# A selective-scan and attention kernel on one core: where the batch statistics are made, how the weights arrive, and in what order the work is issued

**Profile.** One profiled execution on the slowest core, in us unless ns is written; L12 is line 12 of the kernel. 1 busy time (PEld: TensorE's weight loads), 2 busy tenths in 40 slices (PEclk: granted clock), 3 DMA queues, 4 the chain that ended last, 5 costly groups with the idle time before them and its releaser, 6 DMA issues.

```text
span 3046.4 us, 38192 instructions
## 1 busy us (share of the span) xinstructions
PE 2263.8 (74%) x7366; PEld 760.1 (25%) x7366; DVE 2776.1 (91%) x2561; ACT 2479.1 (81%) x3870; POOL 2677.4 (88%) x711
## 2 busy tenths in 40 slices
PE   0567777877778877777877777787777778787766
PEld 0112222222222222222222222222222222222222
DVE  5489999999989999899999999899998999999973
ACT  0477777898978988788887999789897988888857
POOL 0299999999998999799998999989998999999961
PEclk9888888899989999899998999899998999889877
DMA  7345444555455455455554555554554555545530
GB/s 177 101 165 171 167 162 159 167 174 177 161 174 169 161 170 181 141 173 181 181 167 158 177 171 166 173 168 157 175 175 150 174 182 181 170 154 181 176 103 24
DMA packets 158674, 494.41 MB, mean 162 GB/s; under 512 B 23048, under 2 KB 23920, under 8 KB 141072
## 3 DMA queue, kind: packets, MB, share of 16 engines
q1 hardware_dynamic: 158416, 491.65, 49.7%
HBM read 399.68 MB, written 91.88 MB: 161 GB/s over the span
## 4 chain that ended last, share of the span: by engine, by line
issue 29%; POOL 23%; DVE 22%; PE 11%; ACT 9%; DMA 2%; DVEq 1%; SPq 1%; ACTq 1%; POOLq 1%
DVE R L878 14%; POOL D L538 13%; POOL R L544 10%; PE Y L1077 4%; PE Y L1082 4%; ACT DA L669 3%; DVE D L864 2%; PE G L1038 2%; ACT L637 2%; ACT z L636 1%; DVE yv L894 1%; DMA R<-in_x 1%; DVE dl L887 1%; DVE th L912 1%; DVE bst L849 1%
## 5 line engine op out<-in xcount | busy, mean ns | idle before, releaser
L878 DVE TENSOR_TENSOR_SCAN R<-DA,R,D 128x512 f32<-128x512 f32 x1344 | 1646.0, 1265 | 54.7 <-ACT DA L669 48.2
L544 POOL TENSOR_TENSOR R<-R,Cs 128x2048 f32<-128x2048 f32 x384 | 1593.4, 4169 | 104.4 <-DVE R L878 104.3
L669 ACT ACTIVATE DA<-ds,A 128x512 f32<-128x512 f32 x1536 | 1041.5, 684 | 231.5 <-DVE R L878 215.8
L538 POOL TENSOR_TENSOR D<-us,Bs 128x2048 f32<-128x2048 f32 x192 | 872.6, 4545 | 55.2 <-DVE R L878 41.2
L1077 PE MATMUL Y<-R,sumsel 128*32 128x512 f32 x3072 | 480.5, 688 | 247.3 <-DVE yv L894 113.0
L1053 PE MATMUL G<-un,wcv 96*128 96x512 f32 x1024 | 490.7, 612 | 51.1 <-ACT un L615 34.5
L864 DVE TENSOR_TENSOR D<-us,PB 128x2048 f32<-128x2048 f32 x192 | 433.8, 2259 | 10.7 <-DMA us<-lo_d 10.7
L1053 PEld LDWEIGHTS G<-un,wcv 96*128 96x128 f32 x1024 | 188.0, 193 | 347.4 <-issue 267.2
L531 POOL TENSOR_TENSOR du<-dl,u 128x1024 f32<-128x1024 f32 x64 | 150.3, 2349 | 119.6 <-DVE dl L887 119.5
L878 DVE TENSOR_TENSOR_SCAN R<-DA,D 128x512 f32<-128x512 f32 x192 | 224.1, 1206 | 17.2 <-ACT DA L669 10.1
L1082 PE MATMUL Y<-u,wd 128*128 128x512 f32 x256 | 196.9, 862 | 0.0
(11 more groups left out here) (138 smaller groups left out, 2970.9 us busy)
## 6 DMA issues: line engine op xcount, KB each, us to landing
Bs<-bc_d SPq DMA_DIRECT2D x128, 512.0 KB, 4.0
us<-lo_d SPq DMA_DIRECT2D x64, 1024.0 KB, 5.2
ds<-lo_d SPq DMA_DIRECT2D x64, 1024.0 KB, 6.4
Cs<-bc_d SPq DMA_DIRECT2D x128, 512.0 KB, 4.6
us<-hi_d SPq DMA_DIRECT2D x64, 512.0 KB, 5.0
ds<-hi_d SPq DMA_DIRECT2D x64, 512.0 KB, 5.4
lo_d<-du SPq DMA_DIRECT2D x64, 256.0 KB, 2.3
lo_d<-dl SPq DMA_DIRECT2D x64, 256.0 KB, 2.3
```

The lines of the kernel that those rows point to most:

```text
L538: nc.gpsimd.tensor_tensor(shaped(D[:, s % NDBU, :, :], s), low(us, s) if s in LOWS else high(us), of_states(Bs, s), ALU.mult).then_inc(dbu ...
L544: nc.gpsimd.tensor_tensor(shaped(R[:, s, :, 0:T], s), shaped(R[:, s, :, 1:S], s), of_states(Cs, s), ALU.mult).then_inc(hc_done.sem, 1)
L669: nc.scalar.activation(DA[j % NDA][:, :], ds[:, i, :], ACT.Exp, scale=A[:, j:j + 1]).then_inc(exp_done.sem, 1)
L878: nc.vector.tensor_tensor_scan(R[:, s, q, 1:S], DA[j % NDA][:, :], D[:, s % NDBU, q, :], before, ALU.mult, ALU.add).then_inc(scanned.sem, 1)
```

**Starting point.**

| before | value |
|---|---|
| median of 3 runs | 3055.31 us (3047.42 to 3055.8) |
| profiled execution, its own time | 3048.22 us |
| span of the profile | 3046.4 us |
| busy share of the span: VectorE, GpSimd, ScalarE, TensorE | 91%, 88%, 81%, 74% |
| the same from 600 to 2200 us | 96%, 94%, 87%, 78% |
| first scan starts, last scan ends | 132.17, 2941.3 us |
| VectorE's waits for the four products of the fold, seven batches | 29.8 us (15.9, 4.4, 4.6, 4.9) |
| granted TensorE clock, mean | 0.902 |

**Computes.**

```python
def _gn(v, G=32, eps=1e-5):
    g = v.reshape(B_, G, C_ // G, H_, W_)
    m = jnp.mean(g, axis=(2, 3, 4), keepdims=True)
    s = jnp.var(g, axis=(2, 3, 4), keepdims=True)
    return ((g - m) / jnp.sqrt(s + eps)).reshape(v.shape)
...
def step(h, inp):
    dA_t, dBu_t, C_t = inp
    h = dA_t * h + dBu_t
    y = jnp.einsum('ben,bn->be', h, C_t)
    return (h, y)
...
x = x + _L0_conv_ref(_gn(x), ...)
t = _to_tokens(x)
t = t + _L1_attn_ref(_ln_t(t), ...)
t = t + _L1_ffn_ref(_ln_t(t), ...)
x = _from_tokens(t, x)
```

**Patch.**

- Statistics: VectorE reduces batches 0 and 1 only, batch 1 at the start of iteration 0. The chunks of batches 2 to 7 are loaded once more, eleven iterations ahead, and ScalarE makes mean and squared deviation of each with two activations that accumulate; once a batch VectorE aggregates, and two groups of small matmuls and activations give scale and shift.
- Weights: one array for those kept, one for those used once, and the convolution weights, in place of 33 transfers; the zeros of `wx` and `dtw` come with the array.
- The fold's four matmuls and evictions stand at four places in the order of iterations g (products 1 and 2) and g+1 (3 and 4).
- Attention and feed-forward run one chunk later (g-10, g-11); `x1s` and `ths` hold all batches, so that stores into them wait for no load. The order of all engines' programs is new, and with it which PSUM bank (G0 to G3) holds what.

```diff
@@ -20,9 +20,10 @@
 LEAD = 2
 
 
-IN = 10
-AHEAD = 3
-ON = 2
+IN = 12
+ROUNDS = 5
+AHEAD = 2
+ON = 4
...
-            sp_eng.wait_ge(w_clear, 3)
-            for dst, src in weights:
-                sp_eng.dma_start(dst, src).then_inc(w_in, 16)
-
-            for b in range(B):
-                if b >= 2:
-                    sp_eng.wait_ge(gx_used, b - 1)
-                sp_eng.dma_start(gx[b % 2], I["x"][b].rearrange("c (k t) -> c k t", t=T)).then_inc(gx_in[b % 2], 16)
+            xb = [I["x"][n].rearrange("c (k t) -> c k t", t=T) for n in range(2)]
+            half = CH // 2
+            sp_eng.dma_start(gx[0][:, 0:half, :], xb[0][:, 0:half, :]).then_inc(gx_in[0], 16)
+            sp_eng.dma_start(gx[0][:, half:CH, :], xb[0][:, half:CH, :]).then_inc(gx_in[1], 16)
+            sp_eng.dma_start(kept_w[:, :], I["kept"]).then_inc(w_in, 16)
+            sp_eng.dma_start(stage[:, 1024:1024 + I["once"].shape[1]], I["once"]).then_inc(once_in, 16)
+            sp_eng.dma_start(cwb, I["conv_w"].partition_broadcast(C)).then_inc(cwb_in, 16)
...
+            def load_stats(k):
+                sp_eng.wait_ge(gn_dev.sem, gn_dev.at(k - 1))
+                own_wait(sp_eng)
+                t = place(k) * T
+                sp_eng.dma_start(xg[:, :], I["x"][batch(k), :, t:t + T]).then_inc(s_in, 16)
+
...
-                    if there(k - CH):
-                        sp_eng.wait_ge(x1_in, kept(k - CH))
+                    own_wait(sp_eng)
                     t = place(k) * T
-                    sp_eng.dma_start(x1s[:, t:t + T], x1[:, :]).then_inc(x1_out, 16)
+                    sp_eng.dma_start(x1s[batch(k), :, t:t + T], x1[:, :]).then_inc(x1_out, 16)
...
             def iteration(g):
                 if there(g):
-                    spread_delta(g, 1)
-                if there(g + 1):
-                    spill_bc(g + 1)
-                if early(g - 9):
-                    load_x1(g - 9)
-                if there(g - 1):
-                    load_post(g - 1)
+                    load_c(g, 0)
+                if there(g + 2):
+                    load_front(g + 2)
+                if early(g - 12):
+                    store(g - 12)
                 if there(g - 2):
                     keep_th(g - 2)
-                if early(g - 9):
-                    load_th(g - 9)
+                if there(g):
+                    spread_delta(g, 1)
+                if early(g - 10):
+                    load_x1(g - 10)
+                    load_th(g - 10)
+                if there(g - 1):
+                    load_post(g - 1)
                 if there(g):
                     load_c(g, 1)
                 if there(g + 1):
+                    spill_bc(g + 1)
+                if ahead(g + 11):
+                    load_stats(g + 11)
+                if there(g + 1):
+                    spill(g + 1, 0)
...
                 if known(g) and g == LAST + 1:
                     load_late()
...
-            pool.wait_ge(w_ready, 1)
-            pool.wait_ge(gx_used, B)
...
                     product(g, 0)
-                if early(g - 10):
-                    result(g - 10)
-                if there(g):
                     inputs(g, 4)
                 if there(g + 1):
                     delta_u(g + 1)
                 if there(g):
                     product(g, 1)
+                if early(g - 11):
+                    result(g - 11)
+                if there(g):
+                    inputs(g, 5)
                     product(g, 2)
-                    inputs(g, 5)
...
-            act.wait_ge(g_dist, 1)
-            nc.scalar.activation(gt[:, 0, :], G0[0:C, 0:B], ACT.Square).then_inc(g_sq, 1)
-            act.wait_ge(g_var, 1)
-            act.wait_ge(w_ready, 1)
-            nc.scalar.activation(gt[:, 2, :], G1[0:C, 0:B], ACT.Ln, bias=epsn[0:C, :]).then_inc(g_ln, 1)
-            act.wait_ge(g_ln, 1)
-            nc.scalar.activation(gsc[:, :], gt[:, 2, :], ACT.Exp, scale=-0.5).then_inc(g_scale, 1)
-            act.wait_ge(g_shift, 1)
-            act.wait_ge(g_scale, 1)
             act.wait_ge(w_act, 2)
-
-            def set_batch(b):
-                nc.scalar.copy(cgs[:, 0:1], gsc[:, bass.ds(b, 1)])
-                nc.scalar.copy(cgs[:, 1:2], gsh[:, bass.ds(b, 1)]).then_inc(gset.sem, 1)
-                act.wait_ge(gset.sem, gset.at(b))
+            act.wait_ge(w_conv, 1)
+
+            def chunk_mean(k):
+                act.wait_ge(s_in, count(k, 16, 16 - 16 * 2 * CH))
+                if place(k) == 0:
+                    act.wait_ge(gn_aggr.sem, gn_aggr.at(k - CH))
+                i, j = place(k) // 2, 3 * (place(k) % 2)
+                nc.scalar.activation(xg[:, :], xg[:, :], ACT.Identity, scale=1.0 / T,
+                                     accum_out=bsa[:, i, j + 1:j + 2]).then_inc(gn_mean.sem, 1)
+
+            def chunk_dev(k):
+                act.wait_ge(gn_mean.sem, gn_mean.at(k))
+                i, j = place(k) // 2, 3 * (place(k) % 2)
+                nc.scalar.activation(xg[:, :], xg[:, :], ACT.Square, scale=-1.0 * T, bias=bsa[:, i, j + 1:j + 2],
+                                     accum_out=bsa[:, i, j + 2:j + 3]).then_inc(gn_dev.sem, 1)
...
+            def group_square(k, src):
+                act.wait_ge(gn_mm.sem, gn_mm.at(k, 1))
+                nc.scalar.activation(gt[:, 0:1], src[0:C, 0:1], ACT.Square).then_inc(gn_act.sem, 1)
...
+            def group_scale(k, src):
+                act.wait_ge(gn_mm.sem, gn_mm.at(k, 2))
+                nc.scalar.activation(gt[:, 3:4], src[0:C, 0:1], ACT.Ln, bias=epsn[0:C, :]).then_inc(gn_act.sem, 1)
...
+            group_square(0, G0)
+            group_scale(0, G1)
+
+            def set_batch(k):
+                act.wait_ge(gn_act.sem, gn_act.at(k))
+                nc.scalar.copy(cgs[:, 0:1], gsc[:, :])
+                nc.scalar.copy(cgs[:, 1:2], gsh[:, :]).then_inc(gset.sem, 1)
+                act.wait_ge(gset.sem, gset.at(k))
...
@@ -717,90 +737,99 @@
                 nc.scalar.activation(y16[:, :], y16[:, :], ACT.Identity, bias=b2q[:, :]).then_inc(f_yb.sem, 1)
 
             def iteration(g):
+                if there(g):
+                    put_b(g, 1)
+                    decay(g, 0, 1)
+                if early(g - 11):
+                    hidden(g - 11, 2, G1)
+                if place(g + 2) == 0 and later(g + 2):
+                    group_scale(g + 2, G2)
                 if there(g - 2):
                     token_copy(g - 2, G0)
                 if there(g):
-                    decay(g, 0, 1)
-                if early(g - 10):
-                    hidden(g - 10, 2, G1)
...
                     decay(g, 2, 2)
+                    decay(g, 2, 3)
+                if there(g - 1):
+                    inv_std(g - 1, 0, G3)
+                if there(g):
+                    decay(g, 3, 0)
+                if ahead(g + 11):
+                    chunk_mean(g + 11)
+                if there(g):
+                    decay(g, 3, 1)
+                    decay(g, 3, 2)
                 if there(g + 2):
-                    front_evac(g + 2, 0, G2)
-                if there(g):
-                    decay(g, 2, 3)
-                if there(g - 1):
-                    square(g - 1, 0, G1)
-                if there(g + 2):
-                    front_evac(g + 2, 1, G0)
-                if there(g):
-                    decay(g, 3, 0)
-                    decay(g, 3, 1)
-                if there(g - 1):
-                    inv_std(g - 1, 0, G3)
-                if there(g):
-                    decay(g, 3, 2)
+                    front_evac(g + 2, 0, G1)
+                    front_evac(g + 2, 1, G3)
+                if place(g + 3) == 0 and later(g + 3):
+                    group_square(g + 3, G2)
+                if there(g):
                     decay(g, 3, 3)
-                if there(g + 1):
-                    put_b(g + 1, 0)
                 if there(g + 2):
                     front_evac(g + 2, 2, G0)
                 if there(g):
                     decay(g, 4, 0)
-                if early(g - 9):
-                    square_x2(g - 9, G2)
+                if there(g - 1):
...
                 if there(g + 2):
-                    front_evac(g + 2, 3, G3)
-                if there(g - 1):
-                    square(g - 1, 1, G1)
-                if there(g):
-                    decay(g, 5, 1)
-                if early(g - 9):
-                    hidden(g - 9, 0, G2)
-                if there(g - 1):
-                    inv_std(g - 1, 1, G3)
-                if there(g):
-                    decay(g, 5, 2)
+                    front_evac(g + 2, 3, G2)
+                if there(g):
                     decay(g, 5, 3)
-                if there(g + 1):
-                    put_b(g + 1, 1)
-                if early(g - 9):
-                    hidden(g - 9, 1, G2)
+                if early(g - 10):
...
+            def stats(n, halves):
+                for c in range(CH):
+                    if c % (CH // len(halves)) == 0:
```

(220 more changed lines are left out.)

371 lines of the change are left out of this document (169 added, 202 removed).

**Estimate beforehand.** VectorE and the loads of x were taken to bound the head, VectorE (42.0 of 43.9 us a chunk) the steady part. 3055 - 65 + 6 - 15 + 22 + 7 = 3010, likeliest put at 3000 us, range 2955 to 3045.

**Effect.** Change in run time: -2.8%.

| | before | changed |
|---|---|---|
| median | 3054.88 us (4 runs, 3047.42 to 3055.8) | 2965.93 us (4 runs, 2964.99 to 2967.62) |
| ratio | | 0.9715, 95% interval 0.9698 to 0.9731 |
| span of the profiled execution | 3046.4 us | 2965.7 us |

The changed kernel is 2.85% faster, 89 us by the medians and 80.7 us by the two profiled spans (the profiled execution of before was one of its quickest).

A forecast was written before the change was run, and what follows sets the result against it.

The forecast's parts named there:

- the forecast side: Whole kernel: the changed kernel is faster than before, given 0.9; within 0.3% 0.04, slower 0.06.
- the likeliest value: Whole kernel: 3000 us, set below the 3010 us to which the separate terms summed.
- a better order elsewhere: Scans: 1.9 us idle time a chunk that a better order could take; likeliest put at 3000 instead of 3010.
- ScalarE's passes: Steady part: two passes of about 0.7 us for 48 chunks, 67 us; a third reaches the scans, +22 us.
- Head: Ahead of the first scan: first normalisation near 25 us instead of 90.27, saving 65; batch 1's statistics give back 6.
- Fold: Steady part: the fold's chain stops VectorE 29.8 us over seven batches; spread out, 15 us saved, GpSimd being nearly full.
- New order otherwise: Steady part: the new order of the rest counted as zero, since its sign could not be read.
- End: After the scans: one more feed-forward chunk unfinished, priced from roundings 6.8 us apart, +7 us.

**Why the prediction of 3000 us held, and which of its steps did not.**

The measured time, 2966 us, lies within the range of 2955 to 3045 and on the forecast side; the 34 us by which it is under the likeliest value come mostly from one step that was sized far too small, the fold, 44 us short. Part of the closeness is luck: the end was forecast 18 us too cheap, which cancels much of that, and the 10 us that the likeliest value took off for a better order elsewhere were not found there.

**Main cause.** The gain of 89 us has two large parts of about equal size. First, the scans start 65.4 us earlier. With batches 2 to 7 read and reduced ahead of the scans again the changed kernel lost 50.5 us; with the weights in 27 separate transfers ahead of x it lost 13.5 us; together 64. Second, the fold (four small matmuls and evictions in a chain, once a batch) no longer stops the scans. Leaving it out saved 62 us in the kernel before and 2.7 us in the changed one, so about 59 us of its price are gone. How much of that the four places of its steps bring, and how much that the loop's jump back no longer comes right behind it, was not separated. Against these stand 17.5 us for ScalarE's passes (the changed kernel without them took 2948.4 us) and about 25 us at the end. The sum, 64 + 59 - 17.5 - 25 = 80.5 us, leaves some 8 of the 89 us that are not assigned to a part.

- **Head: 65 less 6 predicted, 65.4 measured.** The mechanism was right: VectorE and the loads of x bounded the head. The first normalisation came earlier still (19.6 us, predicted 25): batch 0 and the weights had landed at 15.2 us, where the estimate had 20, and the small steps took the 4.4 us up to 19.6. The statistics of batch 1 cost 4.84 us, where 6 were counted.
- **Fold: 15 predicted, about 59 measured. This is the step that failed.** It took the waits that name the fold, 29.8 us over seven batches, as the whole price and counted on half of them, because GpSimd is nearly as full. (15.9 of them it read as the wait for the fold's first product; they are the wait for the product that applies the finished matrix.) Two things were wrong. First, nothing of these waits was caught up elsewhere. With the fold left out of the kernel before, the seven chunks with a fold became 38.0 us shorter together, 5.4 each: the 4.3 us of waits and about 1 us for the four evictions. That two engines with hardly any idle time, VectorE and a GpSimd that is busy 94% between the scans, cannot make up a stall would explain it, but no run varied how full GpSimd is. Second, the loop's jump back, which the prediction did not count, comes right behind a fold in the kernel before, and the two together cost more than each alone. With the fold left out, the five chunks after a jump became 20.7 us shorter together. With three of the five jumps left out and the fold kept, the three chunks took 42.2 to 43.1 us in place of 48.8 to 49.3. GpSimd's timeline of the kernel before, behind the fold at 1235.8 to 1243.3 us (start us, us, what, idle before):

```profile
1255.55 4.17 POOL L544 TENSOR_TENSOR R<-R,Cs 128x2048 f32<-128x2048 f32 x1 [1.34 <-DVE R L878]
1263.05 4.16 POOL L544 TENSOR_TENSOR R<-R,Cs 128x2048 f32<-128x2048 f32 x1 [3.33 <-DVE R L878]
1267.17 4.51 POOL L538 TENSOR_TENSOR D<-us,Bs 128x2048 f32<-128x2048 f32 x1
1280.43 4.16 POOL L544 TENSOR_TENSOR R<-R,Cs 128x2048 f32<-128x2048 f32 x1 [8.75 <-DVE R L878]
```

  and VectorE's in the same place:

```profile
1267.76 1.28 DVE L878 TENSOR_TENSOR_SCAN R<-DA,R,D 128x512 f32<-128x512 f32 x1 [2.19 <-ACT DA L669]
...
1278.38 0.69 DVE L894 TENSOR_TENSOR yv<-Y,z 128x512 f32<-128x512 f32 x1 [3.92 <-PE Y L1077]
```

  The same two instructions of GpSimd behind a fold that no jump follows, in the kernel with three jumps fewer:

```profile
1623.05 4.17 POOL L544 TENSOR_TENSOR R<-R,Cs 128x2048 f32<-128x2048 f32 x1 [3.23 <-DVE R L878]
...
1632.81 4.17 POOL L544 TENSOR_TENSOR R<-R,Cs 128x2048 f32<-128x2048 f32 x1 [1.08 <-DVE R L878]
```

  The wait of 3.3 us is there with or without the jump; the one of 8.75 us is 1.08 without the jump, and with the fold left out no wait of GpSimd for a scan between 600 and 2700 us is longer than 4.2 us. The step should have read whole chunks, the one with the fold (49.2 us against 43.0) and the one behind it.
- **ScalarE's passes: 22 predicted, 17.5 measured.** The work is 82 us and not 67, as each pass is followed by a 0.19 us read of the accumulator; a fifth of it reached the end, not a third.
- **New order otherwise: zero predicted, small.** Rounds of eight chunks took 346.2 to 347.8 us in the kernel before without the fold and 348.0 to 349.0 in the changed kernel without the passes. Of the loop, taking out three of the five jumps back saved the kernel before 22.7 us. The changed kernel has four, and its chunks after a jump take 45.6 to 46.4 us, 2 to 3 above their neighbours. With the fold left out these chunks take 44.2 to 46.5 us in the kernel before and 45.7 to 46.1 in the changed one, so a jump with no stall ahead of it costs much the same in both. No run moved only the jump away from the fold in the kernel before; that alone might have saved some 20 of the 59 us.
- **End: +7 predicted, +25 measured.** The prediction priced one more unfinished chunk at the pace of the last batch, 6.8 us. That pace belongs to eight chunks that overlap each other. From the last scan to the last batch's fold it took 28.2 us before and 52.9 in the changed kernel, 24.7 more. The extra chunk's rounding came 17.7 us behind the one ahead of it; the other 7 us lie with the two chunks that the kernel before has there too. That such a chunk waits in turn for TensorE, ScalarE and VectorE is read from the two traces; no run undid it.

**What to carry to other kernels.**

Price a stall by the length of the whole period that contains it and of the one behind it, against periods without it, and not by the waits that name it: the fold's 29.8 us of waits were worth 62. Look at what follows a stall directly: 38 of these us lay in the chunks with the fold, 21 in the chunks after a jump that came right behind it. A small dependent chain that visits two in-order engines is worth cutting up, with independent work between its steps: in the changed kernel seven such folds cost 2.7 us together. What is delayed by one pipeline stage to make room is paid once at the end nearer to the latency of a lone item (17.7 us here) than to the rate of overlapped ones (6.8).

**What was not expected of the hardware.**

- A jump back of the loop over a body of eight chunks cost 7.6 us in the kernel before (22.7 us for three), although the longest wait of ScalarE at the jump is 4.2 us. A jump right behind another stall costs more than one that is not: 48.1 to 51.1 us for the chunk after it with the fold ahead, 44.2 to 46.5 with the fold left out.
- An activation that accumulates is followed by a row of its own that reads the accumulator, 0.187 us beside the 0.613 or 0.718 us of the pass.
- The mean granted TensorE clock between the scans was 0.91 in the kernel before and 0.89 in the changed one, which is the faster.
